# Self attention of a decoder layer: four score banks, three maximum banks, one exponential for two heads, and another row order in the stack transfers

## The edit

Scores get a ring of four banks, 4 to 7; the output moves to bank 3; the maxima get a ring of three single banks, 0 to 2. A maximum half still fills two banks, but each bank is signalled, reduced and given back by itself, so that there are two reductions of up to 512 columns in place of one of up to 1024. One exponential covers the two banks of a pair of heads. The stack transfers name the same bytes with the 16 rows of a head as their outermost dimension and the stacked copies or parts (two or one) behind it; queries and keys are reordered alike.

```diff
+M_BANKS = 3
+USES = [1 + (w[0] == "max") for w in WORK_ALL]
+USE_NO = {w: sum(USES[:n]) for n, w in enumerate(WORK_ALL)}
+USES_ALL = sum(USES)
+O_BANK = 3
-P_SLOTS, S_SLOTS = 8, 3
+P_SLOTS, S_SLOTS = 8, 4
...
-src = src[:, b].rearrange("x (g a d h) t -> g a x d (h t)", a=2, d=HD, h=HPAIR)[g % GH]
+src = src[:, b].rearrange("x (g a d h) t -> g a d x (h t)", a=2, d=HD, h=HPAIR)[g % GH]
...
-for h in range(GH):
-    v = step * GH + h
-    act.wait_ge(s_ready, v + 1)
-    act.activation(probs[:, v % P_SLOTS, 0:n], ps[:, 4 + v % S_SLOTS, 0:n], ACT.Exp, scale=SELF_SCALE).then_inc(p_ready, 1)
+for hp in range(HPAIR):
+    v = step * GH + 2 * hp
+    act.wait_ge(s_ready, v + 2)
+    act.activation(probs[:, v % P_SLOTS:v % P_SLOTS + 2, 0:n], ps[:, 4 + v % S_SLOTS:6 + v % S_SLOTS, 0:n], ACT.Exp, scale=SELF_SCALE).then_inc(p_ready, 2)
...
-act.copy(osb[:, qc, :], ps[:, 7, :]).then_inc(o_copied, 1)
+act.copy(osb[:, qc, :], ps[:, O_BANK, :]).then_inc(o_copied, 1)
...
-def next_slot(work):
-    n = SLOT_NO[work]
-    if n >= 2:
-        pe.wait_ge(m_taken, n - 1)
-    return 2 * (n % 2)
+def next_banks(work, count):
+    n = USE_NO[work]
+    if n + count > M_BANKS:
+        pe.wait_ge(m_taken, n + count - M_BANKS)
+    return [(n + a) % M_BANKS for a in range(count)]
...
 for a in range(2):
     rows = slice(HALF * a, HALF * a + SROWS)
-    ins = mm(ps[:, slot + a, 0:n], qst[s][rows, hp, ...], kst[s][rows, hp, k0:k0 + n], True, not diagonal)
+    ins = mm(ps[:, banks[a], 0:n], qst[s][rows, hp, ...], kst[s][rows, hp, k0:k0 + n], True, not diagonal)
+    if not diagonal:
+        ins.then_inc(m_ready, 1)
...
-dve.wait_ge(m_ready, used + 1)
-dve.tensor_reduce(dst, ps[:, slot:slot + 2, 0:n], AX.X, ALU.max, negate=True).then_inc(m_taken, 1)
+for a in range(2):
+    used = USE_NO[("max", g, i)] + a
+    ...
+    dve.wait_ge(m_ready, used + 1)
+    dve.tensor_reduce(dst, ps[:, used % M_BANKS, 0:n], AX.X, ALU.max, negate=True).then_inc(m_taken, 1)
```

More of the change, by code:

```diff
@@ L80 @@
 WORK_ALL = WORK_FIRST + WORK_EARLY + [w for step in range(NG * NST) for w in slot_work(step)] + [("out", NG - 1, 1)]
-SLOT_NO = {w: n for n, w in enumerate(WORK_ALL)}
-assert len(SLOT_NO) == len(WORK_ALL)
+M_BANKS = 3
+USES = [1 + (w[0] == "max") for w in WORK_ALL]
+USE_NO = {w: sum(USES[:n]) for n, w in enumerate(WORK_ALL)}
+USES_ALL = sum(USES)
+assert len(USE_NO) == len(WORK_ALL)
+O_BANK = 3
 GS = 3
-P_SLOTS, S_SLOTS = 8, 3
+P_SLOTS, S_SLOTS = 8, 4
 XH, XD = 16, 64
@@ L460, in _ @@
             sp.wait_ge(o_copied, 2 * NG)
-            sp.wait_ge(m_taken, len(WORK_ALL))
+            sp.wait_ge(m_taken, USES_ALL)
             sp.dma_start(wqx_s[:], rows(wqx)).then_inc(in_cross, 16)
@@ L775, in _ @@
                     exps(g + 1, 1)
-            act.wait_ge(m_taken, len(WORK_ALL))
+            act.wait_ge(m_taken, USES_ALL)
             def copy_normed(c):
@@ L1014, in max_half @@
                     pe.wait_ge(q_in[s], (g // GS + 1) * 16 * STACK_DMAS)
-                slot = next_slot(("max", g, i))
+                banks = next_banks(("max", g, i), 2)
                 diagonal = k0 + n == (qb + 1) * P
@@ L1018, in max_half @@
                     rows = slice(HALF * a, HALF * a + SROWS)
-                    ins = mm(ps[:, slot + a, 0:n], qst[s][rows, hp, qb * P:(qb + 1) * P], kst[s][rows, hp, k0:k0 + n], True, not diagonal)
+                    ins = mm(ps[:, banks[a], 0:n], qst[s][rows, hp, qb * P:(qb + 1) * P], kst[s][rows, hp, k0:k0 + n], True, not diagonal)
+                    if not diagonal:
+                        ins.then_inc(m_ready, 1)
                 if diagonal:
@@ L1023, in max_half @@
                             rows = slice(HALF * a, HALF * (a + 1))
-                            ins = mm(ps[:, slot + a, n - P:n], eye[rows, r, :], maskq[rows, r, :], False, r == 1)
-                ins.then_inc(m_ready, 1)
+                            ins = mm(ps[:, banks[a], n - P:n], eye[rows, r, :], maskq[rows, r, :], False, r == 1)
+                            if r == 1:
+                                ins.then_inc(m_ready, 1)
             def turn_max(g):
-                slot = next_slot(("turn", g, 0))
+                bank, = next_banks(("turn", g, 0), 1)
                 pe.wait_ge(nm_ready, g + 1)
-                pe.transpose(ps[:, slot, 0:P], nmax[:, g % 2, :], ident[:]).then_inc(m_ready, 1)
+                pe.transpose(ps[:, bank, 0:P], nmax[:, g % 2, :], ident[:]).then_inc(m_ready, 1)
             def turn_output(g, qc):
-                slot = next_slot(("out", g, qc))
+                bank, = next_banks(("out", g, qc), 1)
                 pe.wait_ge(o_copied, 2 * g + qc + 1)
                 for k in range(CB):
-                    ins = pe.transpose(ps[:, slot, k * P:(k + 1) * P], osb[:, qc, k * P:(k + 1) * P], ident[:])
+                    ins = pe.transpose(ps[:, bank, k * P:(k + 1) * P], osb[:, qc, k * P:(k + 1) * P], ident[:])
                 ins.then_inc(m_ready, 1)
@@ L1065, in values @@
                 for h in range(GH):
-                    ins = mm(ps[VW * h:VW * h + VW, 7, q0 - qc * CT:CT], vp[s][:, kb, h, :], probs[:, (step * GH + h) % P_SLOTS, 0:n],
+                    ins = mm(ps[VW * h:VW * h + VW, O_BANK, q0 - qc * CT:CT], vp[s][:, kb, h, :], probs[:, (step * GH + h) % P_SLOTS, 0:n],
                              k in (0, CB), k in (CB - 1, NST - 1))
@@ L1134, in _ @@
             pe.wait_ge(in_rest, 64)
-            pe.wait_ge(m_taken, len(WORK_ALL))
+            pe.wait_ge(m_taken, USES_ALL)
             pe.wait_ge(p_ready, NG * NST * GH)
@@ L1476, in take_half @@
                 hp, qb, k0, n = HALVES[i]
[L1477 to L1482, removed]
-                dve.wait_ge(m_ready, used + 1)
-                dve.tensor_reduce(dst, ps[:, slot:slot + 2, 0:n], AX.X, ALU.max, negate=True).then_inc(m_taken, 1)
+                for a in range(2):
+                    used = USE_NO[("max", g, i)] + a
+                    if k0 == 0:
+                        at = a * (NU // 2) + hp * QB + qb
+                        dst = nmax[:, g % 2, at:at + 1]
+                    else:
+                        at = a * (NU // 4) + hp * CB + qb - CB
+                        dst = nmax2[:, g % 2, at:at + 1]
+                    dve.wait_ge(m_ready, used + 1)
+                    dve.tensor_reduce(dst, ps[:, used % M_BANKS, 0:n], AX.X, ALU.max, negate=True).then_inc(m_taken, 1)
                 if i == NHALF - 1:
@@ L1490, in split_max @@
             def split_max(g):
-                used = SLOT_NO[("turn", g, 0)]
+                used = USE_NO[("turn", g, 0)]
                 dve.wait_ge(m_ready, used + 1)
-                t = ps[0:NU, 2 * (used % 2), 0:P]
+                t = ps[0:NU, used % M_BANKS, 0:P]
                 do(dve.tensor_copy(nmp[:, 0, :], t))
@@ L1500, in take_output @@
             def take_output(g, qc):
-                used = SLOT_NO[("out", g, qc)]
+                used = USE_NO[("out", g, qc)]
                 dve.wait_ge(m_ready, used + 1)
-                o = ps[:, 2 * (used % 2), :].rearrange("p (k h w) -> p k h w", k=CB, h=GH)
+                o = ps[:, used % M_BANKS, :].rearrange("p (k h w) -> p k h w", k=CB, h=GH)
                 do(dve.reciprocal(rsum[:, qc], o[:, :, :, HD:HD + 1]))
```

## What the kernel has to compute

```python
q = x @ Wq + bq;  k = x @ Wk + bk;  v = x @ Wv + bv        # 16 heads of 16
att = jnp.einsum('bhqd,bhkd->bhqk', q, k) * scale
att = jnp.where(causal[None, None], att, -jnp.inf)
att = jax.nn.softmax(att, axis=-1)
y = jnp.einsum('bhqk,bhkd->bhqd', att, v)
y = y.transpose(0, 2, 1, 3).reshape(B, T, C) @ Wo + bo
```

## Baseline

| | |
|---|---|
| median of 3 runs | 977.38 us (973.35 to 988.2) |
| the profiled execution, its own time | 971.77 us |
| its span | 970.0 us |
| its mean granted TensorE clock | 0.932 |
| PE busy | 844.4 us (87%) |
| DVE busy | 533.2 us (55%) |
| ACT busy | 480.5 us (50%) |
| POOL busy | 307.4 us (32%) |
| self attention, first stack to last output copy | about 51 to 403 us of the span |

### Its profile

One profiled execution on the slowest core, in us unless ns is written; L12 is line 12 of the kernel. 1 busy time (PEld: TensorE's weight loads), 2 busy tenths in 40 slices (PEclk: granted clock), 3 DMA queues, 4 the chain that ended last, 5 costly groups with the idle time before them and its releaser, 6 DMA issues.

```text
span 970.0 us, 15336 instructions
## 1 busy us (share of the span) xinstructions
PE 844.4 (87%) x5182; PEld 525.0 (54%) x5183; DVE 533.2 (55%) x852; ACT 480.5 (50%) x1223; POOL 307.4 (32%) x734
## 2 busy tenths in 40 slices
PE   4939898888888877779999999998789969999996
PEld 2615443333333332354557565574667857888885
DVE  5506757777776740073555646555244656666662
ACT  1321146666666665325663644643124536666672
POOL 6250032233133223078553544544000600000057
PEclk9979959999999996789999999998989989999998
DMA  7424311111111000280000000000000283588234
GB/s 221 175 65 136 129 41 39 38 59 49 48 41 58 11 2 1 101 301 1 2 1 1 1 1 1 1 1 1 0 1 1 99 321 114 194 293 288 73 104 152
DMA packets 47010, 76.75 MB, mean 79 GB/s; under 512 B 5280, under 2 KB 35040, under 8 KB 45408
## 3 DMA queue, kind: packets, MB, share of 16 engines
q1 hardware_dynamic: 31200, 54.79, 17.2%
q10 hardware_dynamic: 14208, 16.92, 5.1%
q0 software_dynamic: 1536, 4.20, 1.3%
HBM read 52.95 MB, written 22.68 MB: 78 GB/s over the span
## 4 chain that ended last, share of the span: by engine, by line
PE 64%; DMA 9%; DVE 8%; ACT 8%; POOL 5%; issue 4%; SPq 2%; ACTq 0%; DVEq 0%; POOLq 0%
PE ps L947 56%; DMA kst<-qk_parts 7%; ACT probs L754 4%; PE ps L1198 3%; DVE nmax L1484 3%; POOL xn_all L659 2%; ACT px L807 1%; PE ps L954 1%; POOL expert_rows_in L650 1%; SPq L426 1%; POOL x_all L666 1%; PE ps L1038 1%; PE ps L1369 1%; DVE nmx L1552 1%; DVE stats L1413 1%
## 5 line engine op out<-in xcount | busy, mean ns | idle before, releaser
L1484 DVE TENSOR_REDUCE nmax<-ps 128x2 f32<-128x1024 f32 (+1 forms) x192 | 180.2, 957 | 99.0 <-PE ps L947 96.2
L754 ACT ACTIVATE probs<-ps 128x512 f32<-128x512 f32 (+3 forms) x384 | 167.8, 489 | 116.3 <-PE ps L947 111.2
L589 POOL TENSOR_SCALAR_AFFINE_SELECT probs<-probs 128x128 f32<-128x128 f32 x256 | 73.2, 294 | 244.7 <-ACT probs L754 239.8
L807 ACT ACTIVATE px<-ps,nmx 128x154 f32<-128x154 f32 x256 | 96.2, 388 | 94.5 <-DVE nmx L1552 94.5
L630 POOL TENSOR_SCALAR px<-px,rsx 128x128 f32<-128x128 f32 x256 | 91.4, 378 | 112.6 <-DVE rsx L1568 112.4
L947 PE MATMUL ps<-qst,kst 50*128 50x512 f32 (+3 forms) x384 | 91.9, 476 | 38.6 <-ACT probs L754 37.2
L947 PEld LDWEIGHTS ps<-qst,kst 50*128 50x128 f32 x384 | 38.6, 198 | 139.8 <-ACT probs L754 111.3
L1743 DVE TENSOR_TENSOR wgu_l<-wgu,wgu_h 128x2048 fp32r<-128x2048 f32 x31 | 71.1, 2293 | 63.0 <-ACT wgu_h L871 63.0
L947 PE MATMUL ps<-probs,vp 128*32 128x512 f32 (+3 forms) x768 | 95.7, 576 | 0.0
L947 PE MATMUL ps<-kst,qst 48*128 48x512 f32 (+3 forms) x384 | 72.0, 376 | 19.3 <-DMA kst<-qk_parts 16.3
L871 ACT CAST wgu_h<-wgu 128x2048 fp32r x31 | 59.1, 1906 | 28.4 <-issue 23.4
(11 more groups left out here) (206 smaller groups left out, 1479.2 us busy)
## 6 DMA issues: line engine op xcount, KB each, us to landing
wgu<-wgu_dram SPq DMA_DIRECT2D x16, 1024.0 KB, 5.7
qk_parts<-qp ACTq DMA_DIRECT2D x16, 512.0 KB, 4.0
wdn<-wdn_dram SPq DMA_DIRECT2D x16, 512.0 KB, 6.8
qst<-qk_parts SPq DMA_DIRECT2D x16, 256.0 KB
kst<-qk_parts SPq DMA_DIRECT2D x16, 256.0 KB
expert_rows_in<-zeros SPq DMA_DIRECT2D x31, 128.0 KB, 3.2
expert_rows_out<-yo ACTq DMA_DIRECT2D x31, 128.0 KB, 1.8
xg<-expert_rows_in ACTq DMA_DIRECT2D x27, 128.0 KB, 2.2
```

The costliest lines, as they stand in the source:

```text
L589: pool.affine_select(out=t, in_=t, compare_op=ALU.is_ge, fill=0.0, base=0, pattern=[[1, P]], channel_multiplier=-1).then_inc(cut_ready, 1)
L754: act.activation(probs[:, v % P_SLOTS, 0:n], ps[:, 4 + v % S_SLOTS, 0:n], ACT.Exp, scale=SELF_SCALE).then_inc(p_ready, 1)
L807: ins = act.activation(px[:, s, i, 0:SK], ps[:, bank + i % 2, i // 2 * SK:i // 2 * SK + SK], ACT.Exp, bias=nmx[:, s, i:i + 1], accum_out=s ...
L1484: dve.tensor_reduce(dst, ps[:, slot:slot + 2, 0:n], AX.X, ALU.max, negate=True).then_inc(m_taken, 1)
```

## On the chip

The edit cost 0.61% of the run time.

| | before | after |
|---|---|---|
| median | 979.2 us (19 runs, 973.35 to 997.97) | 985.27 us (19 runs, 981.43 to 991.92) |
| ratio to before, 95% interval | | 1.0061 (1.004 to 1.0082) |
| profiled execution, its own time | 971.77 us | 986.66 us |
| its span, mean granted clock | 970.0 us, 0.932 | 984.9 us, 0.920 |

The change costs about 6 us. The two traces differ by 14.9 us, more than the medians do, because the profiled execution of before (971.77 us) was quicker than any of its 19 timed runs; sizes are therefore taken from medians, and traces are used for where the time lies.

The account below looks back on a forecast made before the run. It took the first stack load and the loop's exponential waits as the limits, with VectorE then near TensorE's 26.5 us a group: 977 - 15 - 21 - 3 = 938 us, range 918 to 960.

Parts of the forecast that it names:

- The load: Load of the first stacks, while nothing else runs: with 16 rows outermost all transfers move at the high rate, about 15 us less.
- The cost of twice as many reductions: VectorE in the loop: fixed part about 0.16 us each, adding 3.8 us to a group, 27 us with other work.
- The seven groups with maxima: Loop: four score banks remove 0.61 us exponential waits per step; 31 us a group, 3 us less, about 21 us.
- The last group: End of the loop, the group that has no maxima: some 3 us less.
- The strongest way to the other side: Loop: TensorE and VectorE in lockstep on three banks, 3.2 us a step, costing about 30 us; 992 us; within 2% 0.16.

## Looking back

### Why the prediction was wrong

**The load: right.** It said that the slow part of the first stack transfer came from an outermost dimension of two, and that 16 would give back 15 us. The reordered transfers alone took the kernel from 978.08 to 964.04 us. The first product for a maximum came 13.3 us earlier, not 15: the new load was done at about 56 us, but ScalarE's copies for the cross attention, which that product also waits for, lasted to 60.1 us.

**The cost of twice as many reductions: too high, and harmless.** It reckoned 0.16 us for each more, 3.8 us in a group, and 27 us of VectorE in all. The fixed part was about right: two of the new reductions take 2 x 553 ns, one old one 957 ns, a difference of 149 ns. But reductions that stand back to back overlap, and VectorE's busy time rose by only 1.8 us in a group, from 24.5 to 26.3 us. That this is near 27 is luck, as the terms do not give 27: 180.2 us over eight groups, 3.8 us and 3 us of other work are 29.3 us. With four single banks for the maxima the doubled reductions, each bank given back by itself, cost no time at all (959.52 us, against 964.04 us without them).

**The seven groups with maxima: wrong, and this is the step that failed.** The prediction said that four score banks remove 0.61 us of waiting for an exponential in a step, that TensorE then needs 26.5 us and VectorE 27 us in a group, and that a group would take 31 us in place of 34, 21 us less in all. The wait for exponentials did go: in the loop, TensorE's products waited 36.5 us for exponentials before and 2.9 us after. But the prediction gave the ring of three banks no wait of its own. It noted that a half can't start before the first bank of the last half is reduced, and only took the steps of two 512-column halves for no gain, because there VectorE's four reductions alone fill the step. In fact the ring binds in nearly every step, because the program brings the second half 0.6 us behind the first and then turns to other products: TensorE waits mostly 0.27 to 0.67 us for a reduction in the middle of the step, 37.7 us over the loop, and VectorE runs dry at its end (26.3 us busy of 34.3). The wait it forecast as removed came back one engine further on. A group at the full clock took 34.34 us, after 34.03 us before at a clock of 0.95, and the part of the loop with maxima went from 245.6 to 272.6 us: 27.0 us more in place of 21 less.

**The last group: right, and worth more than forecast.** The prediction gave the group without maxima 3 us. The last ten steps or so went from 31.4 to 20.2 us, with TensorE's clock at 0.92 in place of 0.58. Where the ring of the maxima is idle, the longer score ring with paired exponentials pays.

**The main cause of the measured outcome** is thus the ring of three banks for the maxima. With the score banks and exponentials of before, the new transfers and single-bank reductions, the kernel took 959.52 us with four maximum banks and 1000.31 us with three: 40.8 us for one bank. Shortening the changed kernel's reductions to 128 columns, which gives the banks back sooner and also halves VectorE's busy time, took it from 985.27 to 916.56 us. Four banks for the scores and four for the maxima were not run together: with the output's bank they would be nine, and there are eight.

**What else took from the load's gain.** The prediction had no term for the first group's maxima, which run before the loop. There the halves follow each other without scores between them, and the phase grew from 46.9 to 56.2 us, 9.3 of the 12.1 us that the load had given in the same trace. TensorE's waits for reductions in it went from 2.4 to 9.5 us.

**The clock: no term either.** In the part of the loop with maxima TensorE's mean granted clock was 0.82 in both kernels with three maximum banks, 0.92 in the kernel before, with the transfers alone and with four single banks, and 0.98 with the short reductions. So it goes with that ring; but within the changed kernel, groups of the same work ran at 1.00, 0.91, 0.86 and 0.75, and why it falls in one and not in the next stays open. The falls come without any long stop: ahead of one at 222 us of the changed kernel, TensorE's longest idle time in 14 us was 0.67 us, one wait of this kind a step. What the clock costs can be estimated from such groups: 41.47 us at 0.75 and 34.34 us at 1.00 are 7.1 us for 20.7 us at the lower level, about a third. With maxima, the loop spent 39 us there before and 98 us after, so some 20 of the 27 us it grew by went through the clock.

**The strongest way to the other side** was lockstep of TensorE and VectorE on the three banks, with 3.2 us for a step and 992 us in all, within the 0.16 given to a result within 2%. Its mechanism is the one that the runs showed. That its time was 7 us from the median is luck: a step at the full clock took 2.86 us, not 3.2, and the lower clock, the first group's maxima and the gain in the last steps were not in it.

### What to carry to other kernels

- When two engines hand buffers to each other, comparing their busy times is not enough: the ring must hold what the program issues in one go. Before taking a buffer from one ring for another, write down for one step when each product is issued and which release it needs; here a half of two banks in a ring of three waits on the half just before it, and 36.5 us of waits on one side came back as 37.7 us on the other.
- Undo such a trade one ring at a time: the transfers alone, and with them the single reductions in four banks, were better than the whole change (964.04 and 959.52 us against 985.27 us).
- Look at stretches with and without the other ring's work apart: 27.0 us lost in one and 11.2 us won in the other showed up as 15.8 us.
- A transfer whose outermost dimension is two is worth reordering, but look at what ends next behind it.

### What the runs showed of the hardware

- Reordering the dimensions of a transfer, with the same bytes and rows of 8 KB, raised it from 47 to 59 GB/s to between 117 and 339 GB/s, and the busy share of the DMA engines from about one tenth to mostly nine.
- Splitting a 1024-column maximum into two of 512 columns costs less than two separate fixed parts: the mean of one went from 957 to 553 ns, but the summed busy time of twice as many rose only from 180.2 to 195.5 us, since reductions that stand back to back overlap in the trace (two of them took 1.29 us on the chain, against 0.69 us for one).
- TensorE's clock fell to its lower level at 222 us of the changed kernel after 14 us in which the engine was busy 11.25 us and never idle for as much as a microsecond at a stretch; a group just as busy (27.79 of 34.34 us) stayed at the full clock. "TensorE: Matmul & The Clock Gate" of the Trainium skill (A second HAM failure mode: psum-queue depth-cycling) has such a case: many short pauses while the PSUM banks go round, and a clock that swings. The traces agree in part: 100 us at the lower level in the changed kernel's loop, 9 us when the pauses were shortened; but with four maximum banks, where products waited as often for exponentials, groups of 32.33 us ran wholly at the full clock.
